# One-hots of the matrix build: five VectorE instructions a job become two, and one of the four lane one-hots goes to ScalarE

## Chip, core and metric

The kernel runs on one core of one Trainium2 chip. The metric is the time of one execution on the device in microseconds; the times before are the median of three runs. The trace is of one further execution, taken by the hardware profiler.

## What is computed

A chain of four graph layers on 6250 nodes of 48 features and 200000 edges (src, dst), with a residual and a layer norm after each:

```python
edge_index = jnp.stack([src, dst])
x = _layernorm(x + _L0_gnn_ref(x, edge_index, w_rel1, w_root1, b1, w_rel2, w_root2, b2))
x = _layernorm(x + _L1_gnn_ref(x, edge_index))               # 5 steps of a normalized sum over edges
x = _layernorm(x + _L2_gnn_ref(x, edge_weight, src, dst))    # 10 steps of a weighted sum over edges
x = _layernorm(x + _L3_gnn_ref(x, edge_index, edge_attr_40, edge_weight, node_type_119, node_vec, ...))
```

Each of the 17 sums over edges in the first three layers is of the form `segment_sum(w * x[src], dst)`, the same src and dst each time, so it is a product of x with a fixed matrix of 6250 by 6250: C, the number of edges from a source to a destination, or W, the sum of their weights. The edges come sorted by dst.

## The kernel before

The kernel builds C and W once, as dense matrices in device memory, and then makes the 17 sums as matrix products ("passes"): it loads W or C piece by piece (L616, L627 on SyncE) and multiplies on TensorE (L1159). A last stage goes over the edges again for the fourth layer. The change is in the build.

The build takes the destinations in 784 windows of 8. The edges of a window lie together in the sorted list and are cut into jobs of up to 128 edges; how many jobs a window gets (CAP) is fixed ahead: 60 for the first, then fewer and fewer, with 261 windows of three jobs, 362 of two and three of one; 2458 jobs in all. The edges of a job lie on the 128 partitions. For a job, VectorE (`one_hots`) writes two kinds of one-hot rows for each edge:

- OH_D, 392 columns: 49 tiles of source nodes by the 8 destinations of the window, a one where the edge's (tile, destination) is (L1387);
- OH_S, 4 x 128 columns: the edge's source lane within the tile, once as a one (L1388) and three times (L1390) scaled by one of three bf16 parts that make up the edge's weight exactly.

TensorE then adds OH_S[0]^T x OH_D to the window's bank of counts (L1068) and the three others to its bank of weights (L1070). Windows take turns over three pairs of banks (SLOTS). When a window's jobs are done (semaphore s_jobs), ScalarE copies the two banks into the stage of a unit of 14 windows (`evict`: counts as bf16 at L921, weights as float at L922; s_evict). SyncE stores each full unit to device memory (L592, L593); there are two stages (s_store). One unit later ScalarE goes over the unit's counts in two big activations that sum Relu(count - 255) (`look_over`, L907): a sum over 0 says that some count may be over 256, and so not exact in bf16, and the passes then take another path.

The order of the work is written out by hand, engine by engine, with semaphores between. VectorE runs through the jobs; job j uses buffer j % NB of the one-hots and waits for TensorE to be done with job j - NB (NB = 4). Every 128 jobs (a batch; 20 in all) it computes the keys of the next batch (`key_rows`, L1360 to L1367) and its weight parts (`weight_parts`, L1374 to L1379) from edge records that GpSimd has gathered (L763), TensorE has turned (L1055, L1056) and ScalarE has copied to `cols` (`take_columns`, L897). ScalarE also issues 35 DMAs that fill scratch memory, one every 20 windows.

```python
        v.tensor_scalar(OH_S[u][:, 0, :], iota_b, cols[b][:, 1, c], None, ALU.is_equal)
        for m in range(3):
            ins = v.tensor_scalar(OH_S[u][:, 1 + m, :], iota_b, cols[b][:, 1, c], cols[b][:, 2 + m, c], ALU.is_equal, ALU.mult)
```

Behind the last one-hot VectorE splits a table in three bf16 parts (L1408 to L1413), SyncE stores it (L602), and VectorE checks the counts (L1418 to L1425) and goes on at L1429.

Of the kernel before, what the change touches and what calls it, by code (L numbers as in the profile page):

```python
# [17 lines left out]
P = 128  # L18
TILES = -(-N_NODES // P)
# [13 lines left out]
UNIT = 112  # L33
UPH = HALF // UNIT
MU = TILES * P // UNIT
WIN = 8
WINDOWS = TILES * P // WIN
WPU = UNIT // WIN
WCOLS = TILES * WIN
HB, LB = 25, 32  # L40
FINE = 16
SLOTS = 3
NB = 4
PART = 256
CODE_BITS = 13

# [18 lines left out]
MAX_COUNT = 256.0  # L65
# [70 lines left out]
def gnn_kernel(nc, x, src, dst, edge_attr, edge_weight, node_type, node_vec,  # L136
# [3 lines left out]
    with ctx:  # L140
        def sb(name, shape, dt=F32):
            return ctx.enter_context(nc.sbuf_tensor(name, shape, dt))

        def sem(name):
            return ctx.enter_context(nc.semaphore(name))
# [55 lines left out]
        lanef = sb("lanef", [P, 1])  # L201
        IS = [sb(f"IS{u}", [P, GRP], I32) for u in range(UNR)]
        JS = [sb(f"JS{u}", [P, GRP], I32) for u in range(RING)]
        over = sb("over", [P, 2 * MU])
        limit = sb("limit", [P, 1])
        bad = sb("bad", [P, 2])
        next_i = sb("next_i", [P, 1], I32)
        next_f = sb("next_f", [P, 1])
# [84 lines left out]
        at = 0  # L293
        stageW = [carve(TILES * UNIT, of=slots).rearrange("p (t n) -> p t n", n=UNIT) for _ in range(2)]
        stageC = [carve(TILES * UNIT // 2, BF16, slots).rearrange("p (t n) -> p t n", n=UNIT) for _ in range(2)]
        OH_S = [carve(4 * P // 2, BF16, slots).rearrange("p (k n) -> p k n", k=4) for _ in range(NB)]
        OH_D = [carve(WCOLS // 2, BF16, slots) for _ in range(NB)]
        fetched = [carve(2 * P, I32, slots).rearrange("p (e k) -> p e k", k=2) for _ in range(2)]
        cols = [carve(5 * P, of=slots).rearrange("p (k n) -> p k n", k=5) for _ in range(2)]
        ints = [carve(P, I32, slots) for _ in range(4)]  # L300
        keyed = [carve(2 * P, of=slots).rearrange("p (k n) -> p k n", k=2) for _ in range(2)]
        wpart = carve(P // 2, BF16, slots)
# [95 lines left out]
        s_jobs = sem("s_jobs")  # L398
        s_evict = sem("s_evict")
        s_store = [sem(f"s_store{u}") for u in range(2)]  # L400
        s_over = sem("s_over")
        s_slow_dve = sem("s_slow_dve")
        s_slow_blank = sem("s_slow_blank")
        s_slow_zero = sem("s_slow_zero")
# [320 lines left out]
        def _(g):  # L725
# [29 lines left out]
            st.done(g.tensor_copy(iota_w, iota_j))  # L755
            st.done(g.tensor_copy(before_s, before[:, 0:LB]))
            st.done(g.memset(ones_s, 1.0))
            st.done(g.memset(limit[:, :], 1.0 - MAX_COUNT))
# [97 lines left out]
        def _(act):  # L856
# [39 lines left out]
                    act.wait_ge(s_onehot, P * (b - 1))  # L896
                act.copy(cols[b % 2][:, 0:3, :], bank[6 + b % 2][:, 0:3 * P].rearrange("p (k n) -> p k n", k=3)).then_inc(s_cols, 1)  # L897

            def look_over(g):


                act.wait_ge(s_evict, WPU * (g + 1))
                if g:
                    act.wait_ge(s_over, g)
                for k, t in enumerate((slice(0, TILES // 2), slice(TILES // 2, TILES))):
                    to = (B, Fb[1])[k][:, :, :].rearrange("p t d -> p (t d)").bitcast(BF16)[:, 0:(t.stop - t.start) * UNIT].rearrange("p (t n) -> p t n", n=UNIT)
                    ins = act.activation(to, stageC[g % 2][:, t, :], ACT.Relu, bias=limit[:, :], accum_out=over[:, 2 * g + k:2 * g + k + 1])  # L907
                ins.then_inc(s_over, 1)

            def evict(w):  # L910


                g, wi = divmod(w, WPU)
                if wi == 0 and g >= 2:
                    act.wait_ge(s_store[g % 2], 32 * (g // 2))
                    act.wait_ge(s_over, g - 1)
                if wi == 2 and g >= 1:
                    look_over(g - 1)
                act.wait_ge(s_jobs, FIRST_JOB[w + 1])
                two = [ps[:, (2 * (w % SLOTS) + k) * 512:(2 * (w % SLOTS) + k) * 512 + WCOLS].rearrange("p (t n) -> p t n", n=WIN) for k in range(2)]  # L920
                act.copy(stageC[g % 2][:, :, wi * WIN:(wi + 1) * WIN], two[1])  # L921
                act.copy(stageW[g % 2][:, :, wi * WIN:(wi + 1) * WIN], two[0]).then_inc(s_evict, 1)  # L922

            take_columns(0)
            taken_batches, pieces = 1, 0
            for w in range(WINDOWS):
                while taken_batches < BATCHES and FIRST_JOB[w] > P * (taken_batches - 1) + 20:
                    take_columns(taken_batches)
                    taken_batches += 1
                evict(w)  # L930
                if w >= 8 and w % 20 == 0 and pieces < SCRATCH_DMAS:
                    scratch_piece(pieces)
                    pieces += 1
            look_over(MU - 1)
# [71 lines left out]
        def _(pe):  # L1006
# [52 lines left out]
            for j, (w, k) in enumerate(JOBS):  # L1059
                if j % P == 16 and j // P + 1 < BATCHES:  # L1060
                    turn(j // P + 1)
                u = j % NB
                if k == 0 and w >= SLOTS:
                    pe.wait_ge(s_evict, w - SLOTS + 1)
                pe.wait_ge(s_onehot, j + 1)
                oW, oC = (bank[2 * (w % SLOTS) + m][:, 0:WCOLS] for m in range(2))
                edge = dict(start=k == 0, stop=k == CAP[w] - 1)
                nc.tensor.matmul(oC, OH_S[u][:, 0, :], OH_D[u], **edge)  # L1068
                for m in range(3):
                    ins = nc.tensor.matmul(oW, OH_S[u][:, 1 + m, :], OH_D[u], start=k == 0 and m == 0, stop=k == CAP[w] - 1 and m == 2)  # L1070
                ins.then_inc(s_jobs, 1)


# [176 lines left out]
        def _(v):  # L1250
# [130 lines left out]
            def one_hots(j):  # L1381


                u, c, b = j % NB, slice(j % P, j % P + 1), j // P % 2
                if j >= NB:
                    v.wait_ge(s_jobs, j - NB + 1)
                v.tensor_scalar(OH_D[u], iota_w, cols[b][:, 0, c], None, ALU.is_equal)  # L1387
                v.tensor_scalar(OH_S[u][:, 0, :], iota_b, cols[b][:, 1, c], None, ALU.is_equal)  # L1388
                for m in range(3):
                    ins = v.tensor_scalar(OH_S[u][:, 1 + m, :], iota_b, cols[b][:, 1, c], cols[b][:, 2 + m, c], ALU.is_equal, ALU.mult)  # L1390
                ins.then_inc(s_onehot, 1)

            key_rows(0)
            weight_parts(0)
            for j in range(N_JOBS):
# [17 lines left out]
            v.tensor_copy(stab3[:, :, 2, :], stab).then_inc(s_stab, 1)  # L1413


            v.wait_ge(s_over, MU)
            v.wait_ge(s_evict, WINDOWS)
            st.done(v.tensor_reduce(bad[:, 1:2], over[:, :], AX, ALU.max))  # L1418
            st.done(v.tensor_scalar(bad[:, 1:2], bad[:, 1:2], 0.0, None, ALU.is_gt))
            st.done(v.tensor_tensor(bad[:, 0:1], bad[:, 0:1], bad[:, 1:2], ALU.max))  # L1420
            v.tensor_copy(cols[0][:, 0, 0:D], bad[:, 0:1].to_broadcast([P, D])).then_inc(s_large, 1)
            v.wait_ge(s_largeT, 1)
# [424 lines left out]
```

## Time and profile before

| | |
|---|---|
| median of three runs | 11201.05 us (11200.25 to 11210.21) |
| the profiled execution, its time | 11202.72 us |
| its span in the trace | 11200.9 us |
| busy in the span | PE 8675.0 (77%), DVE 5129.7 (46%), POOL 3427.2 (31%), ACT 1832.3 (16%) |
| mean granted TensorE clock | 0.861 of 2.4 GHz |

PE is TensorE's matmuls, PEld its weight loads, DVE VectorE, ACT ScalarE, POOL GpSimd, SP SyncE; a q behind a name is that engine's DMA queue or sequencer. The busy shares are means over stages with different limits: the build lies between about 260 and 2945 us of the span, the passes from about 3060 to 8920, and the edge stage behind them. So a stage is read from stretches of its own.

### The profile page before, as it was taken

How to read it: one execution, taken by the hardware profiler on the slowest of the kernel's cores; microseconds unless marked ns; L12 is line 12 of the kernel's file. 1: busy time of each engine (PE TensorE's matmuls, PEld its weight loads, DVE VectorE, ACT ScalarE, POOL GpSimd, SP SyncE). 2: the span in 40 equal slices, each digit the busy share in tenths (PEclk: the TensorE clock that was granted, in tenths of full speed). 3: DMA queues.
4: the chain of work that ended last, by engine and by line, in shares of the span. 5: the costliest groups of instructions: out<-in, count | busy, mean ns of one | idle time of the engine just before them, and what ended most of it. 6: DMA issues, size and time to landing. Idle time of an engine off the chain costs nothing.

```text
span 11200.9 us, 159673 instructions
## 1 busy us (share of the span) xinstructions
PE 8675.0 (77%) x51313; PEld 4312.1 (38%) x51313; DVE 5129.7 (46%) x17441; ACT 1832.3 (16%) x2970; POOL 3427.2 (31%) x3526
## 2 busy tenths in 40 slices
PE   5777777777688999799999999999888745555553
PEld 5222222222354555433333333333333244444443
DVE  4999999999755444300000000000000145555555
ACT  0012333455300000011111011010000011111111
POOL 1111111100000000054545454543000077777774
PEclk6999999999789999899999999999999955555555
DMA  1022322344478999899999999999999933333334
GB/s 25 18 87 121 137 107 111 131 169 164 142 267 310 365 365 356 289 390 385 392 385 391 389 388 389 388 389 397 410 410 410 345 64 62 63 63 62 63 62 42
DMA packets 1500023, 2660.88 MB, mean 238 GB/s; under 512 B 567637, under 2 KB 949749, under 8 KB 1478583
## 3 DMA queue, kind: packets, MB, share of 16 engines
q1 hardware_dynamic: 1380535, 2467.16, 60.1%
q0 software_dynamic: 111680, 114.40, 5.2%
q10 hardware_dynamic: 7536, 76.01, 1.7%
q8 instruction: 131, 2.15, 0.1%
q14 instruction: 141, 1.16, 0.0%
HBM read 2330.11 MB, written 359.04 MB: 240 GB/s over the span
## 4 chain that ended last, share of the span: by engine, by line
SPq 35%; DVE 26%; PE 16%; POOL 14%; issue 7%; DMA 1%; POOLq 0%; ACT 0%; DVEq 0%; ACTq 0%
SPq L627 27%; DVE slots L1390 15%; POOL slots L763 14%; PE ps L1159 13%; SPq L616 7%; DVE slots L1387 5%; DVE slots L1388 4%; PE ps L1035 1%; PE ps L1169 1%; DMA slots<-W_d 0%; PE ps L1109 0%; DVE ST L1638 0%; DMA slots<-hv_d,JS 0%; SPq L533 0%; PE ps L1104 0%
## 5 line engine op out<-in xcount | busy, mean ns | idle before, releaser
L1159 PE MATMUL ps<-slots,F 128*49 128x448 f32 x13720 | 3197.2, 561 | 321.0 <-DMA slots<-W_d 320.3
L817 POOL DMA_INDIRECT coef_d<-work,IS x1568 | 1518.2, 968 | 3721.6 <-DVE work L1629 3269.2
L763 POOL DMA_INDIRECT slots<-hv_d,JS x1664 | 1623.5, 976 | 1710.9 <-DVE JS L1751 1204.5
L1390 DVE TENSOR_SCALAR slots<-side,slots 128x128 bf16<-128x128 bf16 x7374 | 1952.6, 347 | 0.0
L1159 PEld LDWEIGHTS ps<-slots,F 128*49 128x49 f32 x13720 | 1007.8, 127 | 2237.8 <-issue 2208.6
L1070 PE MATMUL ps<-slots 128*128 128x392 bf16 x7374 | 1653.5, 334 | 0.0
L1159 PE MATMUL ps<-slots 128*49 128x448 bf16 x14406 | 1389.0, 354 | 62.6 <-DVEq L1743 41.5
L1245 PE MATMUL ps<-slots 128*128 128x49 f32 x3328 | 757.5, 415 | 778.2 <-DVE slots L1775 778.2
L1068 PE MATMUL ps<-slots 128*128 128x392 bf16 x2458 | 836.2, 340 | 618.9 <-DVE slots L1390 571.9
L1638 DVE COPY ST<-ps 49x448 f32<-49x448 f32 x238 | 149.3, 627 | 2422.7 <-PE ps L1159 2415.5
L1245 PEld LDWEIGHTS ps<-slots 128*128 128x128 f32 x3328 | 724.9, 330 | 821.6 <-issue 821.6
L1159 PEld LDWEIGHTS ps<-slots 128*49 128x49 bf16 x14406 | 790.4, 105 | 644.2 <-issue 72.2
L1626 DVE COPY IS<-srcT 128x8 int32 x196 | 33.7, 172 | 1927.7 <-PE ps L1139 1385.7
L1387 DVE TENSOR_SCALAR slots<-side,slots 128x392 bf16<-128x392 bf16 x2458 | 870.2, 354 | 0.7
L1070 PEld LDWEIGHTS ps<-slots 128*128 128x128 bf16 x7374 | 727.1, 99 | 359.7 <-issue 27.4
L763 POOL DMA_INDIRECT slots<-rec_d,slots x160 | 172.6, 1079 | 2210.9 <-PE ps L1056 1941.9
L1068 PEld LDWEIGHTS ps<-slots 128*128 128x128 bf16 x2458 | 236.7, 96 | 1538.5 <-DVE slots L1390 996.4
L1388 DVE TENSOR_SCALAR slots<-side,slots 128x128 bf16<-128x128 bf16 x2458 | 705.1, 287 | 0.0
L974 ACT COPY ST<-ps 49x448 f32<-49x448 f32 x238 | 125.3, 526 | 3432.0 <-PE ps L1159 3432.0
L921 ACT CAST slots<-ps 128x392 bf16<-128x392 f32 x784 | 382.9, 488 | 1731.6 <-PE ps L1070 1731.5
L1001 ACT CAST slots<-ps 128x1024 bf16<-128x1024 f32 x208 | 210.5, 1012 | 1715.9 <-PE ps L1231 1715.9
L1784 DVE TENSOR_TENSOR slots<-slots,ps 128x49 f32 x832 | 171.5, 206 | 538.5 <-DVE slots L1784 464.2
(275 smaller groups left out, 6058.5 us busy)
## 6 DMA issues: line engine op xcount, KB each, us to landing
slots<-W_d SPq DMA_DIRECT2D x980, 1568.0 KB, 19.0
slots<-Cb_d SPq DMA_DIRECT2D x686, 784.0 KB, 6.6
W_d<-slots SPq DMA_DIRECT2D x56, 2744.0 KB, 8.0
Cb_d<-slots SPq DMA_DIRECT2D x56, 1372.0 KB, 12.3
coef_d<-TMP ACTq DMA_DIRECT2D x8, 5355.0 KB, 16.4
slots<-coef_d SPq DMA_DIRECT2D x208, 204.0 KB, 2.6
work<-ea_d SPq DMA_DIRECT2D x196, 160.0 KB, 15.5
ea_d<-in_edge_attr ACTq DMA_DIRECT2D x25, 1250.0 KB, 6.0
```

Source lines behind the costliest of these rows:

```text
L616: sp.dma_start(EA[:, q, :, :], ea_d[ds((k * BG_GRP + q) * (GRP * P), GRP * P), :] .rearrange("(c p) r -> p c r", p=P)).then_inc(s_ea[q], 16)
L627: sp.dma_start(to[:, c * CH * HALF:(c + 1) * CH * HALF].rearrange("p (u n) -> p u n", u=UPH), quarters[ds(UPH * (2 * j + h), UPH), :, c * ...
L763: return g.indirect_dma_start(out=to, out_offset=None, in_=table, in_offset=bass.IndirectOffsetOnAxis(ap=index, axis=0))
L817: g.indirect_dma_start(out=coef_d[:, :], out_offset=bass.IndirectOffsetOnAxis(ap=IS[q][:, c:c + 1], axis=0), in_=CO[:, q, c, :], in_offset ...
L921: act.copy(stageC[g % 2][:, :, wi * WIN:(wi + 1) * WIN], two[1])
L1068: nc.tensor.matmul(oC, OH_S[u][:, 0, :], OH_D[u], **edge)
L1070: ins = nc.tensor.matmul(oW, OH_S[u][:, 1 + m, :], OH_D[u], start=k == 0 and m == 0, stop=k == CAP[w] - 1 and m == 2)
L1159: ins = nc.tensor.matmul(part[h][o:o + D1, 0:HALF].rearrange("p (u n) -> p u n", u=UPH), FP[parity][:, m % 3, t, 0:D1] if bf16 else Fb[par ...
L1245: ins = nc.tensor.matmul(bank[u][:, c // 2 * D1:(c // 2 + 1) * D1], LANE[u][:, c * P:(c + 1) * P], MSG[u][:, c, :], start=c % 2 == 0, stop ...
L1387: v.tensor_scalar(OH_D[u], iota_w, cols[b][:, 0, c], None, ALU.is_equal)
L1388: v.tensor_scalar(OH_S[u][:, 0, :], iota_b, cols[b][:, 1, c], None, ALU.is_equal)
L1390: ins = v.tensor_scalar(OH_S[u][:, 1 + m, :], iota_b, cols[b][:, 1, c], cols[b][:, 2 + m, c], ALU.is_equal, ALU.mult)
```

## The change

Eight buffers of one-hots take the place of four; they lie in two tensors (B, Fb[1]) that look_over wrote to. VectorE now writes three of the four lane one-hots of a job in a single scalar_tensor_tensor, 3 x 128 columns, with the factors of three neighbouring columns of `cols`: the first and second weight part, and a constant one. ScalarE makes the third from the plain one-hot, by a copy scaled with the third part, and a new semaphore (s_third) tells TensorE, which takes that matmul last. These copies stand in ScalarE's program ahead of the evictions, up to six jobs past the window's end. The eviction of counts becomes a Relu with a row sum; look_over goes, and the check at the end is that no row's sum over a window's 392 counts is over 256.

```diff
-NB = 4
+NB = 8
...
-        cols = [carve(5 * P, of=slots).rearrange("p (k n) -> p k n", k=5) for _ in range(2)]
+        cols = [carve(6 * P, of=slots).rearrange("p (k n) -> p k n", k=6) for _ in range(2)]
...
+        in_B = B[:, :, :].rearrange("p t d -> p (t d)").bitcast(BF16)
+        in_F = Fb[1][:, :, :].rearrange("p t d -> p (t d)").bitcast(BF16)
+        OH_S = [in_B[:, n * 4 * P:(n + 1) * 4 * P].rearrange("p (k n) -> p k n", k=4) for n in range(NB)]
+        OH_D = [in_F[:, n * WCOLS:(n + 1) * WCOLS] for n in range(NB)]
+        THIRD, FIRST, SECOND, ONE = range(4)
...
-            def look_over(g):
-
-
-                act.wait_ge(s_evict, WPU * (g + 1))
-                if g:
-                    act.wait_ge(s_over, g)
...
-                    ins = act.activation(to, stageC[g % 2][:, t, :], ACT.Relu, bias=limit[:, :], accum_out=over[:, 2 * g + k:2 * g + k + 1])
-                ins.then_inc(s_over, 1)
+            def third_part(j):
+
+
+                u, c, b = j % NB, slice(j % P, j % P + 1), j // P % 2
+                act.wait_ge(s_onehot, j + 1)
+                act.activation(OH_S[u][:, THIRD, :], OH_S[u][:, ONE, :], ACT.Copy, scale=cols[b][:, 2 + THIRD, c]).then_inc(s_third, 1)
...
-                    act.wait_ge(s_over, g - 1)
-                if wi == 2 and g >= 1:
-                    look_over(g - 1)
...
-                act.copy(stageC[g % 2][:, :, wi * WIN:(wi + 1) * WIN], two[1])
+                act.activation(stageC[g % 2][:, :, wi * WIN:(wi + 1) * WIN], two[1], ACT.Relu, accum_out=sums[:, w:w + 1])
...
+                while thirds < min(N_JOBS, FIRST_JOB[w + 1] + NB - 2):
+                    third_part(thirds)
+                    thirds += 1
                 evict(w)
...
-                nc.tensor.matmul(oC, OH_S[u][:, 0, :], OH_D[u], **edge)
-                for m in range(3):
-                    ins = nc.tensor.matmul(oW, OH_S[u][:, 1 + m, :], OH_D[u], start=k == 0 and m == 0, stop=k == CAP[w] - 1 and m == 2)
+                nc.tensor.matmul(oC, OH_S[u][:, ONE, :], OH_D[u], **edge)
+                for n, m in enumerate((FIRST, SECOND, THIRD)):
+                    if m == THIRD:
+                        pe.wait_ge(s_third, j + 1)
+                    ins = nc.tensor.matmul(oW, OH_S[u][:, m, :], OH_D[u], start=k == 0 and n == 0, stop=k == CAP[w] - 1 and n == 2)
...
-                v.tensor_scalar(OH_S[u][:, 0, :], iota_b, cols[b][:, 1, c], None, ALU.is_equal)
-                for m in range(3):
-                    ins = v.tensor_scalar(OH_S[u][:, 1 + m, :], iota_b, cols[b][:, 1, c], cols[b][:, 2 + m, c], ALU.is_equal, ALU.mult)
-                ins.then_inc(s_onehot, 1)
-
+                which = slice(FIRST, ONE + 1)
+                v.scalar_tensor_tensor(OH_S[u][:, which, :], iota_b.unsqueeze(1).to_broadcast([P, 3, P]), cols[b][:, 1, c],
+                                       cols[b][:, 2 + FIRST:3 + ONE, c].to_broadcast([P, 3, P]), ALU.is_equal, ALU.mult).then_inc(s_onehot, 1)
...
+            for c in cols:
+                v.memset(c[:, 2 + ONE, :], 1.0)
...
-            v.wait_ge(s_over, MU)
             v.wait_ge(s_evict, WINDOWS)
-            st.done(v.tensor_reduce(bad[:, 1:2], over[:, :], AX, ALU.max))
-            st.done(v.tensor_scalar(bad[:, 1:2], bad[:, 1:2], 0.0, None, ALU.is_gt))
+            st.done(v.tensor_reduce(bad[:, 1:2], sums, AX, ALU.max))
+            st.done(v.tensor_scalar(bad[:, 1:2], bad[:, 1:2], MAX_COUNT, None, ALU.is_gt))
```

In the order of instructions the change shows at two places. The first is ScalarE's program among the windows of two jobs, around the last of a unit's windows; before (L921 and L922 are the evictions, L907 is look_over, L888 a scratch DMA):

```order
L921 CAST slots<-ps 128x49x8 [waits s_jobs,s_over,s_store0]
L922 COPY slots<-ps 128x49x8
L921 CAST slots<-ps 128x49x8 [waits s_jobs]
L922 COPY slots<-ps 128x49x8
L907 ACTIVATE B,over<-slots,limit 128x2688 [waits s_over,s_evict]
L907 ACTIVATE F,over<-slots,limit 128x2800
```

And with the change (L905 is third_part, L915 and L916 are the evictions, L889 a scratch DMA):

```order
L905 ACTIVATE B<-B,slots 128x128 [waits s_onehot] x2
L915 ACTIVATE slots<-ps 128x49x8 [waits s_jobs,s_store0]
L916 COPY slots<-ps 128x49x8
L905 ACTIVATE B<-B,slots 128x128 [waits s_onehot] x2
L915 ACTIVATE slots<-ps 128x49x8 [waits s_jobs]
L916 COPY slots<-ps 128x49x8
```

Two copies, each with a wait for VectorE, now stand ahead of each window's pair of evictions, and the two big activations are gone.

The second is TensorE's program at the first job of a window; before (a job is one row of L1068 and one of L1070):

```order
L1068 MATMUL ps<-slots 128x392 [waits s_onehot,s_evict]
L1070 MATMUL ps<-slots 128x392 x3
L1068 MATMUL ps<-slots 128x392 [waits s_onehot]
L1070 MATMUL ps<-slots 128x392 x3
```

With the change a job is three rows:

```order
L1064 MATMUL ps<-F1,B 128x392 [waits s_onehot,s_evict]
L1068 MATMUL ps<-F1,B 128x392 x2
L1068 MATMUL ps<-F1,B 128x392 [waits s_third]
L1064 MATMUL ps<-F1,B 128x392 [waits s_onehot]
```

The last matmul of each job waits a second time, now for ScalarE; the number of matmuls is the same.

## Rows read from the trace of the kernel before

**Rows 1.** The page's chain that ended last, by line, as shares of the span.

```profile
SPq L627 27%; DVE slots L1390 15%; POOL slots L763 14%; PE ps L1159 13%; SPq L616 7%; DVE slots L1387 5%; DVE slots L1388 4%; PE ps L1035 1%; PE ps L1169 1%; DMA slots<-W_d 0%; PE ps L1109 0%; DVE ST L1638 0%; DMA slots<-hv_d,JS 0%; SPq L533 0%; PE ps L1104 0%
```

**Rows 2.** Stretches: busy us and count of each engine, granted clock, DMA share, GB/s.

```profile
262.00:2945.00 2683.00, 2073.34 (x9883) 793.31 (x9884) 2676.59 (x12547) 960.28 (x1803) 257.58 (x240) 0.98 0.29 117
2945.00:2982.00 37.00, 1.76 (x9) 0.53 (x6) 11.30 (x17) 8.67 (x11) 0.00 (x0) 0.58 1.16 170
```

**Rows 3.** Groups in the build: busy us, mean ns, idle before and its releasers.

```profile
L1068 PE MATMUL ps<-slots 128*128 128x392 bf16 x2458 | 836.2, 340 | 618.9 <-DVE slots L1390 571.9 <-ACT slots L922 12.0
...
L921 ACT CAST slots<-ps 128x392 bf16<-128x392 f32 x784 | 382.9, 488 | 1731.6 <-PE ps L1070 1731.5
```

**Rows 4.** Timeline of VectorE, two-job windows: start us, us, instruction.

```profile
2476.20 0.33 DVE L1387 TENSOR_SCALAR slots<-side,slots 128x392 bf16<-128x392 bf16 x1
2476.43 0.26 DVE L1388 TENSOR_SCALAR slots<-side,slots 128x128 bf16<-128x128 bf16 x1
2476.59 0.77 DVE L1390 TENSOR_SCALAR slots<-side,slots 128x128 bf16<-128x128 bf16 x3
2477.26 0.33 DVE L1387 TENSOR_SCALAR slots<-side,slots 128x392 bf16<-128x392 bf16 x1
```

**Rows 5.** VectorE, two-tensor operations elsewhere: groups by shape, then the timeline.

```profile
L1768 DVE TENSOR_TENSOR slots<-ps,slots 128x384 f32<-128x384 f32 x416 | 212.6, 553 | 361.4 <-PE ps L1240 352.7 <-DMA slots<-hv_d,JS 8.7
...
L1775 DVE TENSOR_TENSOR slots<-slots 128x384 f32<-128x384 f32 x208 | 114.4, 550 | 0.0
...
L1508 DVE SCALAR_TENSOR_TENSOR edge<-ewT,TMP 128x1568 f32<-128x1568 f32 x1 | 2.3, 2270 | 1.7 <-ACT ewT L977 1.7
...
9007.40 1.02 DVE L1768 TENSOR_TENSOR slots<-ps,slots 128x384 f32<-128x384 f32 x2 [1.62 <-PE ps L1240]
```

**Rows 6.** Timeline of TensorE behind a stall.

```profile
2473.71 0.34 PE L1068 MATMUL ps<-slots 128*128 128x392 bf16 x1 [0.78 <-ACT slots L922]
...
2474.39 0.33 PE L1068 MATMUL ps<-slots 128*128 128x392 bf16 x1
...
2475.38 0.33 PE L1068 MATMUL ps<-slots 128*128 128x392 bf16 x1 [0.17 <-DVE slots L1390]
```

**Rows 7.** Groups of ScalarE by shape.

```profile
L998 ACT CAST slots<-slots 128x1024 bf16<-128x1024 f32 x208 | 218.0, 1048 | 54.9 <-DVE slots L1757 54.9
L1001 ACT CAST slots<-ps 128x1024 bf16<-128x1024 f32 x208 | 210.5, 1012 | 1715.9 <-PE ps L1231 1715.9
...
L965 ACT ACTIVATE work<-ps,eb_t 96x512 f32<-96x512 f32 x196 | 133.9, 683 | 728.6 <-PE ps L1133 728.6
...
L962 ACT COPY work<-ps 80x512 f32<-80x512 f32 x196 | 114.1, 582 | 1182.3 <-PE ps L1127 1182.3
...
L965 ACT ACT_TABLE_LOAD x21 | 26.9, 1283 | 0.4
```

**Rows 8.** Timeline of ScalarE behind a unit's end.

```profile
2593.57 0.20 ACT L907 ACTIVATION_READ_ACCUMULATOR F<-slots,limit 128x1 f32 x1
2593.66 0.48 ACT L921 CAST slots<-ps 128x392 bf16<-128x392 f32 x1
2594.02 0.50 ACT L922 COPY slots<-ps 128x392 f32<-128x392 f32 x1
...
2594.40 0.51 ACT L921 CAST slots<-ps 128x392 bf16<-128x392 f32 x1
```

**Rows 9.** The page's DMA issues: KB each, median us to landing.

```profile
W_d<-slots SPq DMA_DIRECT2D x56, 2744.0 KB, 8.0
Cb_d<-slots SPq DMA_DIRECT2D x56, 1372.0 KB, 12.3
```

**Rows 10.** Timeline behind the last one-hot.

```profile
2945.47 1.86 DVE L1408 CAST TMP<-work 128x1568 bf16<-128x1568 f32 x1
...
2954.77 13.86 SPq L602 DMA_DIRECT2D stab_d<-TMP  x1
...
2981.55 0.81 DVE L1429 MEMSET work<- 49x896 f32 x1 [24.82 <-DMA stab_d<-TMP]
```

More of the change, by code:

```diff
@@ L203, in gnn_kernel @@
         JS = [sb(f"JS{u}", [P, GRP], I32) for u in range(RING)]
-        over = sb("over", [P, 2 * MU])
-        limit = sb("limit", [P, 1])
         bad = sb("bad", [P, 2])
@@ L295, in gnn_kernel @@
         stageC = [carve(TILES * UNIT // 2, BF16, slots).rearrange("p (t n) -> p t n", n=UNIT) for _ in range(2)]
-        OH_S = [carve(4 * P // 2, BF16, slots).rearrange("p (k n) -> p k n", k=4) for _ in range(NB)]
-        OH_D = [carve(WCOLS // 2, BF16, slots) for _ in range(NB)]
+        sums = carve(WINDOWS, of=slots)
         fetched = [carve(2 * P, I32, slots).rearrange("p (e k) -> p e k", k=2) for _ in range(2)]
-        cols = [carve(5 * P, of=slots).rearrange("p (k n) -> p k n", k=5) for _ in range(2)]
+        cols = [carve(6 * P, of=slots).rearrange("p (k n) -> p k n", k=6) for _ in range(2)]
         ints = [carve(P, I32, slots) for _ in range(4)]
@@ L400, in gnn_kernel @@
         s_store = [sem(f"s_store{u}") for u in range(2)]
-        s_over = sem("s_over")
+        s_third = sem("s_third")
         s_slow_dve = sem("s_slow_dve")
@@ L757, in _ @@
             st.done(g.memset(ones_s, 1.0))
-            st.done(g.memset(limit[:, :], 1.0 - MAX_COUNT))
             st.done(g.tensor_copy(ident_bf[:, :], ident[:, :]))
@@ L897, in take_columns @@
                 act.copy(cols[b % 2][:, 0:3, :], bank[6 + b % 2][:, 0:3 * P].rearrange("p (k n) -> p k n", k=3)).then_inc(s_cols, 1)
-            def look_over(g):
-                act.wait_ge(s_evict, WPU * (g + 1))
-                if g:
-                    act.wait_ge(s_over, g)
-                for k, t in enumerate((slice(0, TILES // 2), slice(TILES // 2, TILES))):
-                    to = (B, Fb[1])[k][:, :, :].rearrange("p t d -> p (t d)").bitcast(BF16)[:, 0:(t.stop - t.start) * UNIT].rearrange("p (t n) -> p t n", n=UNIT)
-                    ins = act.activation(to, stageC[g % 2][:, t, :], ACT.Relu, bias=limit[:, :], accum_out=over[:, 2 * g + k:2 * g + k + 1])
-                ins.then_inc(s_over, 1)
+            def third_part(j):
+                u, c, b = j % NB, slice(j % P, j % P + 1), j // P % 2
+                act.wait_ge(s_onehot, j + 1)
+                act.activation(OH_S[u][:, THIRD, :], OH_S[u][:, ONE, :], ACT.Copy, scale=cols[b][:, 2 + THIRD, c]).then_inc(s_third, 1)
             def evict(w):
@@ L915, in evict @@
                     act.wait_ge(s_store[g % 2], 32 * (g // 2))
-                    act.wait_ge(s_over, g - 1)
-                if wi == 2 and g >= 1:
-                    look_over(g - 1)
                 act.wait_ge(s_jobs, FIRST_JOB[w + 1])
                 two = [ps[:, (2 * (w % SLOTS) + k) * 512:(2 * (w % SLOTS) + k) * 512 + WCOLS].rearrange("p (t n) -> p t n", n=WIN) for k in range(2)]
-                act.copy(stageC[g % 2][:, :, wi * WIN:(wi + 1) * WIN], two[1])
+                act.activation(stageC[g % 2][:, :, wi * WIN:(wi + 1) * WIN], two[1], ACT.Relu, accum_out=sums[:, w:w + 1])
                 act.copy(stageW[g % 2][:, :, wi * WIN:(wi + 1) * WIN], two[0]).then_inc(s_evict, 1)
             take_columns(0)
-            taken_batches, pieces = 1, 0
+            taken_batches, pieces, thirds = 1, 0, 0
             for w in range(WINDOWS):
@@ L933, in _ @@
                     pieces += 1
-            look_over(MU - 1)
             assert taken_batches == BATCHES and pieces == SCRATCH_DMAS, (taken_batches, pieces)
```

## Prediction, made before the change was run

> **What bounds the kernel now.** I read the chain of work that ended last first. Most of it is the matrix passes, but three of its entries are the one-hot instructions of VectorE: L1390 15%, L1387 5%, L1388 4%, together 24% of the span [rows 1]. So the build of the matrices holds about 2,690 us of the end time, and the change touches the build alone. The stretch view gives each engine's share of it: from 262 to 2945 us VectorE is busy for 2676.59 of 2683.00 us, TensorE for 2073, ScalarE for 960, GpSimd for 258; the granted clock of TensorE is 0.98, its upper level of 2.4 GHz [rows 2]. The instruction groups say who waits: TensorE idles 571.9 us ahead of a job's first matmul for the one-hots of L1390, ScalarE 1731.6 us ahead of an eviction for the matmuls [rows 3]. Nothing else is full: VectorE's queue sets the time of every job.
>
> The time of a job is read from starts, not from durations, since successive VectorE instructions overlap. In the timeline L1387 lasts 0.33 us but L1388 starts 0.23 us after it; L1388's successor starts 0.16 us later; the three of L1390 take 0.67 us to the next L1387 [rows 4]. That is 1.06 us for a job. 2458 jobs make 2605.5 us; the stretch from the first L1387 to the work behind the last is 2683.5 us (261.94 to 2945.47), so the 20 batches' key rows and weight parts put some 78 us between them.
>
> **The change, part by part.** *VectorE* loses four of five instructions of a job and gets one scalar_tensor_tensor over 3 x 128 = 384 columns. The destination one-hot stays: 0.23 us. The new instruction is not in the trace. Its nearest rows are two-tensor operations of the same 128x384 size: 550 ns for L1775, and L1768 lasts 553 with the second of two ending 1.02 us after the first began, so one starts 0.467 us after the other [rows 5]. These have no per-partition scalar; the new one has one. Its price is read from L1390 against L1388: the same shape, two such scalars against one, 0.223 against 0.16 us, so 0.06 us [rows 4]. I take 0.467 + 0.06 = 0.527 us. The low end is 0.467, if the scalar's fetch is hidden. The high end comes from the scalar_tensor_tensor L1508, 2270 ns for 1568 columns, 1.45 ns each [rows 5]: 384 x 1.45 = 557 ns, plus a whole step of L1388, 0.16 us, for its start, gives 0.72. L1508 writes every third word, the new one writes densely, so I stay near L1775 and L1768, which write densely. A job then takes VectorE 0.23 + 0.527 = 0.757 us, and the build 2458 x 0.757 + 78 = 1939 us: 744 us less, if no other engine takes longer.
>
> *TensorE* has the same four matmuls a job; the last now also waits for ScalarE. Its own pace shows where it has caught up work to do: after the stall that ended at 2473.71 the next job starts at 2474.39, 0.68 us later, its wait already satisfied, while the third comes at 2475.38 because VectorE has no more [rows 6]. With one more satisfied wait I take 0.68 to 0.70 us, under 0.757. So TensorE is next in line, with 8 to 10% to spare.
>
> *ScalarE* gets 2458 scaled copies of 128 columns, and they stand in its queue ahead of the evictions, six jobs in advance. The price: a column costs (1012 - 582)/512 = 0.84 ns; a copy out of SBUF of 1024 columns takes 1048 ns, so 188 fixed; a per-partition scalar adds 683 - 582 = 101 ns [rows 7]. 188 + 108 + 101 = 397 ns; successors start 0.11 us before the end (evictions last 0.49 and start 0.38 us apart [rows 8]), so 0.29 us is its share of the queue. It is bounded by 0.40 (no overlap) above and 0.19 (no scalar) below. For a scaling the Trainium skill ("ScalarE: Activation LUTs", Rules for kernel authors) advises VectorE, not ScalarE; the trace agrees for the single instruction, 0.22 us there against 0.29 here. What counts is whose queue is full, and with the third left in VectorE's new instruction its 128 columns would add 0.13 us to every job.
>
> The eviction of counts gets a row sum, which adds the accumulator read: its successor starts 0.09 us after it [rows 8]. A window is 0.38 + 0.09 + 0.38 = 0.85 us of evictions. With two jobs (362 windows, 724 jobs) that is 0.85 + 2 x 0.29 = 1.43 us, with the scratch DMAs and column copies 1.46, against 1.51 of VectorE; with three jobs (261 windows) 1.72 against 2.27. ScalarE just fits. The two big activations of each unit go (5.2 us at a stretch); they held TensorE for 12.0 us in all [rows 3] and VectorE never, so I count nothing for them.
>
> *New waits.* Behind the wait for the one-hot on ScalarE stand that window's evictions, the column copies and the scratch DMAs. A window's eviction now comes after the third copy of the job five past its end; TensorE needs that bank three windows on, in two-job windows at the fourth job after it. So TensorE runs some four jobs behind VectorE there, and eight buffers allow that; four would not. I count nothing for it, and if the cover is gone the price is rival 2's.
>
> *DMA and GpSimd.* The 56 stores of each kind land 8.0 and 12.3 us after issue [rows 9], and a stage has one unit's time, 14 x 1.51 = 21 us at the shortest, before its reuse; the load of the engines in the build rises from 0.29 [rows 2] to about 0.4. GpSimd's 258 us fit into 1939.
>
> *The tail.* Behind the last one-hot the path is VectorE's table split from 2945.47, SyncE's 13.86 us store from 2954.77, and VectorE resumes at 2981.55 [rows 10]. The count check lies beside that store. So the missing last activations give nothing, and the longer reduction over 784 sums costs nothing.
>
> **The sum:** 11202.7 (the profiled execution, 1.7 over the median of the runs) - 744 = 10459; with a microsecond or two for filling the longer chain, 10460 us.
>
> **Rivals.** *1: the new instruction is cheaper and the bound passes on.* At 0.467 VectorE needs 0.697 a job: 2458 x 0.697 + 78 = 1791; TensorE at 0.68 and ScalarE's 1.46 in two-job windows then add some 15, which gives about 10325. For it: the two-tensor rows themselves [rows 5]. Against it: a scalar has its price in every VectorE row that differs by one. The Trainium skill ("VectorE: DVE Perf Modes", The TRN2 errata) states 58 cycles plus the columns over the mode's rate: by it a job is an estimated 0.62 us of VectorE, TensorE's 0.68 decides, and the end is near 10235. The trace differs: L1387 starts its successor after 0.23 us, not 0.16 [rows 4]. So I give that end little.
>
> *2: ScalarE decides in the two-job windows.* If its short copies do not overlap (0.40), such a window takes 0.85 + 0.80 + 0.03 = 1.68 us, 0.84 a job against VectorE's 0.757 + 0.032 of batch work: 724 x 0.05 = 37 us more, 10500. If nothing overlaps (evictions 0.49 + 0.20 + 0.50) it is 2.02 us, 160 us more there and 14 in three-job windows: 10635. For it: the margin is 3%, and every copy has a wait of its own. Against it: the evictions back to back do overlap [rows 8].
>
> *3: the new instruction is dearer.* At its high end of 0.72 it adds 0.19 x 2458 = 474 us: 10930. For it: only L1508 is the same operation on as many operands with floats. Against it: two-tensor rows of the very size.
>
> *4, the other side: function tables.* Relu and the scaled copy now alternate on ScalarE. If each change loaded a table, at 1283 ns [rows 7], a window would cost 3.42 us plus 0.29 a job; two- to seven-job windows would all go at ScalarE's pace, and the build would take some 3460 us: about 11,980. It decides from 1.7 us of extra work a window on average. Against it: Relu (L907) stands between copies in the timeline, with no load between [rows 8].
>
> *5: the change does not do what it says.* A row sum over 256 would send the kernel down its slow path, far over 12,000 us. The first window, the fullest, has room for 60 x 128 edges over 128 lanes, 60 a lane, and the padding has 176 a source: both under 256.
>
> **How the numbers follow.** Forecast (10420 to 10500): 0.50. Rival 1: 0.20. Rival 2: 0.20, of it half above 10500. Rival 3: 0.06. Rivals 4 and 5 together 0.03; 0.01 for a loss I see no place for that eats the gain. The range 10310 to 10660 holds the forecast and rivals 1 and 2 but for their outermost ends, the two ScalarE bounds among them. Under 0.2% (22 us) of difference a measurement can't tell from none; faster by more 0.96, within 0.01, slower 0.03.
>
> **What would show it.** Right: VectorE busy through the build, its two instructions starting 0.23 and 0.53 us after each other's start, TensorE waiting for VectorE or ScalarE at less than 0.1 us a job, no load of tables, the same 36 us behind the last one-hot. Wrong: idle time of VectorE ahead of L1385 (its wait for a buffer), most in windows of two jobs, would be rival 2; a job pace near 0.68 with VectorE idle rival 1; a long scalar_tensor_tensor rival 3; ACT_TABLE_LOAD in the build rival 4.

## The result and the profile after

The change makes the kernel faster: 10560.07 us in the median of four runs (10554.52 to 10562.23) against 11201.68 before, a ratio of 0.9425 (95% interval 0.9409 to 0.9441). The forecast was 10460 us. The range to 10660 held the time, but the band 10420 to 10500, to which half of the chances had gone, did not. Of the 744 us that were forecast 642 came. The profiled execution took 10561.26 us, its span is 10559.5.

The build now runs from the first L1385 at 261.47 us to 2298.34 us: 2037 us, forecast 1939. So the 98 us that are missing are missing there. First the chain that ended last, by line, as the page of the changed kernel gives it:

```profile
SPq L629 28%; POOL slots L764 23%; PE ps L1157 15%; SPq L618 8%; POOL work L764 7%; DVE B L1387 2%; PE ps L1031 1%; DVE F L1385 1%; PE ps L1167 1%; DMA slots<-W_d 1%; PE ps L1107 0%; DMA slots<-coef_d 0%; DVE ST L1636 0%; DMA slots<-hv_d,JS 0%; SPq L535 0%
```

VectorE's part (L1387 2%, L1385 1%) has all but gone from the chain, and in its place stands not TensorE or ScalarE but GpSimd's gathers: L764 is on the chain with 23% and 7%; the first holds, as before, the gathers of the last stage [rows 1]. Together they have 16% more of the span than before, some 1700 us; that is for how long GpSimd stands on the chain, and not what it costs. The stretch view of the build of the changed kernel, with the columns of [rows 2]:

```profile
262.00:2300.00 2038.00, 1820.59 (x9881) 881.82 (x9881) 1936.96 (x5174) 1553.34 (x4818) 1734.65 (x239) 0.97 0.38 154
```

And VectorE's one entry among the waits of that stretch (who waited, for whom: us in all, times, longest):

```profile
DVE slots L1358 <- DMA slots<-rec_d,slots: 94.6, 13, 10.7
```

VectorE is busy for 1937 of 2038 us. It waits 13 times, 94.6 us in all, at the first of its key rows (L1358, L1360 before) for the edge records that GpSimd gathers. GpSimd is busy for 1735 us, where it was busy for 258 [rows 2], with the same gathers. Without the wait the build is 2037 - 95 = 1942 us, 3 over the forecast.

The pace between the waits is the one forecast. VectorE's timeline (start us, us, instruction):

```profile
600.32 0.30 DVE L1385 TENSOR_SCALAR F<-side,slots 128x392 bf16<-128x392 bf16 x1
...
600.55 0.60 DVE L1387 SCALAR_TENSOR_TENSOR B<-side,slots 128x384 bf16<-128x384 bf16 x1
...
601.08 0.30 DVE L1385 TENSOR_SCALAR F<-side,slots 128x392 bf16<-128x392 bf16 x1
```

The destination one-hot starts the long instruction after 0.23 us, and that one starts the next job 0.53 us later: 0.76 us a job (forecast 0.23 and 0.527, from [rows 4, 5]). TensorE, where it has work in stock (first matmul of three jobs):

```profile
600.21 0.33 PE L1064 MATMUL ps<-F,B 128*128 128x392 bf16 x1
...
600.88 0.33 PE L1064 MATMUL ps<-F,B 128*128 128x392 bf16 x1
...
601.54 0.33 PE L1064 MATMUL ps<-F,B 128*128 128x392 bf16 x1
```

It takes 0.66 us a job, with both waits satisfied (0.68 to 0.70 was taken, from [rows 6]). ScalarE in the windows of two jobs:

```profile
2001.49 0.51 ACT L915 ACTIVATE slots<-ps 128x392 bf16<-128x392 f32 x1
...
2001.87 0.23 ACT L915 ACTIVATION_READ_ACCUMULATOR slots<-ps 128x1 f32 x1
...
2001.96 0.51 ACT L916 COPY slots<-ps 128x392 f32<-128x392 f32 x1
2002.33 0.73 ACT L905 ACTIVATE B<-B,slots 128x128 bf16<-128x128 bf16 x2
...
2002.92 0.52 ACT L915 ACTIVATE slots<-ps 128x392 bf16<-128x392 f32 x1
```

From one Relu to the next it takes 1.43 us, 0.84 of eviction and 0.59 for two scaled copies; the sum had 1.43 from [rows 7, 8], of 0.85 and 0.58. No load of a table lies between Relu and copy.

What broke the forecast is in GpSimd's timeline. One whole stretch between two key rows, 696 to 800 us:

```profile
696.49 69.07 POOL L764 DMA_INDIRECT slots<-rec_d,slots  x1 [0.30 <-issue]
765.86 0.94 POOL L764 DMA_INDIRECT slots<-rec_d,slots  x1 [0.30 <-issue]
767.10 1.02 POOL L764 DMA_INDIRECT slots<-rec_d,slots  x1 [0.30 <-issue]
768.43 1.11 POOL L764 DMA_INDIRECT slots<-rec_d,slots  x1 [0.30 <-issue]
769.85 1.22 POOL L764 DMA_INDIRECT slots<-rec_d,slots  x1 [0.30 <-issue]
771.37 20.25 POOL L764 DMA_INDIRECT slots<-rec_d,slots  x1 [0.30 <-issue]
791.92 0.94 POOL L764 DMA_INDIRECT slots<-rec_d,slots  x1 [0.30 <-issue]
793.17 0.94 POOL L764 DMA_INDIRECT slots<-rec_d,slots  x1 [0.30 <-issue]
```

And VectorE's timeline there, without its jobs: the first row of the weight parts, and the first key row behind the wait:

```profile
764.52 0.21 DVE L1372 CAST slots<-slots 128x128 bf16<-128x128 f32 x1
...
795.64 0.28 DVE L1358 TENSOR_SCALAR slots<-slots 128x128 int32<-128x128 int32 x1 [4.84 <-DMA slots<-rec_d,slots]
```

Two gathers last 69.07 and 20.25 us; the others take about 1 us, as they did before (258 us for 240). The long ones end when VectorE leaves its run of jobs: the first at 765.56, in the weight parts that VectorE began at 764.52, the second at 791.62, when VectorE had stopped to wait for just these records, until 795.64 (the wait ahead of it is 4.84 us). So one gather hangs for each run of VectorE's jobs, the next few pass, and the rest of the batch's fourteen (eight of edge records, six of node tables) are caught up while VectorE stands or computes keys. A batch has two such runs: from the key rows to the weight parts, and from there to the next key rows.

Behind the build little has changed: VectorE's table split at 2298.34, SyncE's store at 2307.54, which takes longer, and VectorE again at 2337.39, 39 us against 36 [rows 10]; from there to the end of the span it is 8222 us against 8219. VectorE's return in its timeline:

```profile
2337.39 0.81 DVE L1427 MEMSET work<- 49x896 f32 x1 [27.20 <-DMA stab_d<-TMP]
```

### The profile page after: what moved, and what is told of

It is laid out like the page before. It is cut to its first block, busy times and chain, and to the rows that moved or that the text cites. A ratio compares the mean times of both kernels' runs of the same rounds, so it can differ in the third digit from the quotient of the medians.

```text
span 10559.5 us, 155261 instructions
## 1 busy us (share of the span) xinstructions
PE 8424.6 (80%) x51313; PEld 4401.3 (42%) x51313; DVE 4386.9 (42%) x10069; ACT 2421.5 (23%) x5988; POOL 4907.8 (46%) x3525
## 4 chain that ended last, share of the span: by engine, by line
SPq 36%; POOL 30%; PE 18%; issue 8%; DVE 6%; DMA 1%; POOLq 0%; ACT 0%; DVEq 0%; ACTq 0%
SPq L629 28%; POOL slots L764 23%; PE ps L1157 15%; SPq L618 8%; POOL work L764 7%; DVE B L1387 2%; PE ps L1031 1%; DVE F L1385 1%; PE ps L1167 1%; DMA slots<-W_d 1%; PE ps L1107 0%; DMA slots<-coef_d 0%; DVE ST L1636 0%; DMA slots<-hv_d,JS 0%; SPq L535 0%
## 5 line engine op out<-in xcount | busy, mean ns | idle before, releaser
L764 POOL DMA_INDIRECT slots<-hv_d,JS x1664 | 1625.9, 977 | 1710.0 <-DVE JS L1749 1203.9
L1068 PE MATMUL ps<-F,B 128*128 128x392 bf16 x7374 | 1670.1, 333 | 20.3 <-ACT B L905 17.6
L1387 DVE SCALAR_TENSOR_TENSOR B<-side,slots 128x384 bf16<-128x384 bf16 x2458 | 1484.1, 604 | 0.0
L764 POOL DMA_INDIRECT slots<-rec_d,slots x160 | 971.9, 6074 | 284.6 <-DVE slots L1329 225.1
L905 ACT ACTIVATE B<-B,slots 128x128 bf16<-128x128 bf16 x2458 | 967.3, 404 | 493.6 <-DVE B L1387 491.2
L1064 PE MATMUL ps<-F,B 128*128 128x392 bf16 x2458 | 828.2, 337 | 206.8 <-DVE B L1387 123.3
L1068 PEld LDWEIGHTS ps<-F,B 128*128 128x128 bf16 x7374 | 728.0, 99 | 525.9 <-ACT B L905 109.8
L1385 DVE TENSOR_SCALAR F<-side,slots 128x392 bf16<-128x392 bf16 x2458 | 762.9, 310 | 0.7
L764 POOL DMA_INDIRECT work<-e_d,side x49 | 714.3, 14578 | 14.9 <-issue 14.9
L1064 PEld LDWEIGHTS ps<-F,B 128*128 128x128 bf16 x2458 | 240.3, 98 | 639.2 <-ACT slots L916 300.9
```

Of the source, the lines that this page charges most:

```text
L764: return g.indirect_dma_start(out=to, out_offset=None, in_=table, in_offset=bass.IndirectOffsetOnAxis(ap=index, axis=0))
L905: act.activation(OH_S[u][:, THIRD, :], OH_S[u][:, ONE, :], ACT.Copy, scale=cols[b][:, 2 + THIRD, c]).then_inc(s_third, 1)
L1064: nc.tensor.matmul(oC, OH_S[u][:, ONE, :], OH_D[u], **edge)
L1068: ins = nc.tensor.matmul(oW, OH_S[u][:, m, :], OH_D[u], start=k == 0 and n == 0, stop=k == CAP[w] - 1 and n == 2)
L1387: v.scalar_tensor_tensor(OH_S[u][:, which, :], iota_b.unsqueeze(1).to_broadcast([P, 3, P]), cols[b][:, 1, c], cols[b][:, 2 + FIRST:3 + ONE ...
```

## Experiments

Theory P: the two instructions that VectorE now alternates keep GpSimd from its work on SBUF for as long as a run of jobs lasts; the records come late; that is the 95 us. Rival Q: the gathers suffer from the faster pace, from ScalarE's traffic or from the denser stores, and VectorE's instruction doesn't matter. The chips differ by up to 0.2% (the kernel before took 11226.51, 11211.31 and 11211.52 us beside the three sets of runs), so ratios to the kernel before are compared; 0.001 is 11 us.

**The instruction undone (e1).** Three single instructions stand for the long one; the third one-hot stays on ScalarE.

```diff
-                which = slice(FIRST, ONE + 1)
-                v.scalar_tensor_tensor(OH_S[u][:, which, :], ...).then_inc(s_onehot, 1)
+                v.tensor_scalar(OH_S[u][:, FIRST, :], iota_b, cols[b][:, 1, c], cols[b][:, 2 + FIRST, c], ALU.is_equal, ALU.mult)
+                v.tensor_scalar(OH_S[u][:, SECOND, :], iota_b, cols[b][:, 1, c], cols[b][:, 2 + SECOND, c], ALU.is_equal, ALU.mult)
+                v.tensor_scalar(OH_S[u][:, ONE, :], iota_b, cols[b][:, 1, c], None, ALU.is_equal).then_inc(s_onehot, 1)
```

> The scalar_tensor_tensor is undone alone: VectorE writes the plain one-hot and the first and second part with three tensor_scalar instructions; the third stays on ScalarE, eight buffers, row sums. Theory P (the missing 100 us are GpSimd's: its record gathers get stuck while VectorE runs jobs with an instruction of two SBUF tensors, and VectorE then waits for records at its key rows): gathers back at about 1.05 us each, no wait for records, a job 0.23 + 0.22 + 0.22 + 0.16 = 0.83 us, time 11203 - (2683 - 2458 x 0.83 - 78) = about 10640. Rival Q (the gathers suffer from the faster pace of the build, from ScalarE's added traffic or from the denser stores, whatever VectorE's instruction): gathers stay at several us in the mean, the wait stays near 95 us, about 10735.

Measured: 10685.28 us, ratio 0.9519 (0.9503 to 0.9534), which is 10663 on the first chip. The groups of its gathers in the build (busy us, mean ns, idle before):

```profile
L764 POOL DMA_INDIRECT slots<-rec_d,slots x147 | 148.5, 1010 | 1541.3 <-PE ps L1052 1501.4 <-issue 39.9
L764 POOL DMA_INDIRECT work<-in_L_gnn_emb,side x49 | 51.1, 1043 | 14.9 <-issue 14.9
L764 POOL DMA_INDIRECT work<-e_d,side x49 | 48.1, 982 | 14.9 <-issue 14.9
```

All gathers are back at 1 us, and VectorE's one wait for records in the build is the 5 us at its start. A job takes 0.84 us from start to start, not the 0.83 of the expectation; over 2458 jobs that is the 23 us between 10663 and 10640. ScalarE's copies, the row sums and the eight buffers are all still there, so none of them holds GpSimd. What e1 leaves of Q is the pace, as its jobs are slower than the change's 0.76; e2 has that pace again.

**One SBUF tensor instead of two (e2).** The compared lane numbers come from PSUM. To free a bank for them, the transposes of the records share one bank in place of two. The copy in PSUM is float32 where the one in SBUF is bf16, so the place and the type change together.

```diff
-                o = bank[6 + b % 2]
+                o = bank[6]
...
+            iota_p = bank[7][:, 0:P]
+            st.done(v.tensor_copy(iota_p, iota_b))
...
-                v.scalar_tensor_tensor(OH_S[u][:, which, :], iota_b.unsqueeze(1).to_broadcast([P, 3, P]), cols[b][:, 1, c],
+                v.scalar_tensor_tensor(OH_S[u][:, which, :], iota_p.unsqueeze(1).to_broadcast([P, 3, P]), cols[b][:, 1, c],
```

> The lane numbers that the scalar_tensor_tensor compares are read from PSUM (a bank freed by giving the batch's transposes one bank for two), so that it has one SBUF tensor instead of two; all else as in the change. Theory P: gathers at about 1 us, no wait for records, the same 0.76 us a job: about 10460, the prediction's sum. If two SBUF tensors are not the reason (rival Q), the gathers and the 95 us stay: about 10560. If PSUM makes the instruction dearer, the time rises by 25 us for each 0.01 us.

Measured: 10473.55 us, ratio 0.9329 (0.9313 to 0.9345), 1% better than the change; on the first chip's scale 10450, 10 under the forecast, which lies inside the interval (10432 to 10468). Its record gathers (busy us, mean ns, idle):

```profile
L764 POOL DMA_INDIRECT slots<-rec_d,slots x148 | 158.5, 1071 | 1347.6 <-PE ps L1052 1307.4 <-issue 40.2
```

And VectorE's timeline in e2:

```profile
1000.43 0.30 DVE L1385 TENSOR_SCALAR F<-side,slots 128x392 bf16<-128x392 bf16 x1
1000.66 0.60 DVE L1387 SCALAR_TENSOR_TENSOR B<-ps,slots 128x384 bf16<-128x384 f32 x1
1001.19 0.30 DVE L1385 TENSOR_SCALAR F<-side,slots 128x392 bf16<-128x392 bf16 x1
```

The long instruction costs the same 0.53 us with one operand in PSUM, and the gathers take 1.07 us. With the pace of the change and free gathers, the last of Q falls: it is the instruction. The shared bank was not run by itself; in the change TensorE turns records at 704.9 and at 811.0 us, and the gather from 771.37 to 791.62 hung with no transpose beside it. So the sum of the prediction was right for a kernel in which GpSimd gets through.

**A pause every 16 jobs (e3).**

```diff
+                if j % 16 == 0 and j:
+                    v.wait_ge(s_onehot, j)
```

> VectorE waits once every 16 jobs for the end of its own last one-hot before it goes on; nothing else differs from the change. 153 such waits cost some 0.1 us each, 15 us in all. Theory P, if any moment without a VectorE instruction sets a stuck gather free: no gather longer than 16 jobs (12 us), the wait for records goes from 95 us to under 10: about 10480. If so short a pause does not free it, the gathers stay at up to 70 us: about 10575. Rival Q also says 10575.

Measured: 10515.19 us, ratio 0.9367 (0.9351 to 0.9383), between the two numbers. GpSimd's timeline:

```profile
1424.38 8.07 POOL L764 DMA_INDIRECT slots<-rec_d,slots  x1 [0.30 <-issue]
1432.75 0.94 POOL L764 DMA_INDIRECT slots<-rec_d,slots  x1 [0.30 <-issue]
1434.00 1.12 POOL L764 DMA_INDIRECT slots<-rec_d,slots  x1 [0.30 <-issue]
1435.43 1.22 POOL L764 DMA_INDIRECT work<-in_L_gnn_emb,side  x1 [0.31 <-issue]
1436.95 8.07 POOL L764 DMA_INDIRECT work<-e_d,side  x1 [0.30 <-issue]
```

Each pause frees the hung gather; three pass, and the next one hangs until the next pause, 12.57 us from end to end, the time of 16 jobs and a pause. VectorE no longer waits for records (5.8 us, at the start). The pauses are dearer than forecast: e3 lies 0.0038 or 43 us over e2, 0.28 us for each of 153, where the expectation had 0.1 us each. The traces say where it goes. The step over a pause takes 0.946 us in the median against 0.761 between other jobs, as successive instructions no longer overlap there: 28 us. 62 destination one-hots last over 0.4 us (15 in e2), each beside a gather, some 10 us more:

```profile
1433.27 0.52 DVE L1387 TENSOR_SCALAR F<-side,slots 128x392 bf16<-128x392 bf16 x1
```

And the long instruction follows a destination one-hot after 0.232 us against 0.229 in e2, 7 us over all jobs.

**The other instruction from PSUM (e7).** The long instruction keeps two SBUF tensors; the destination one-hot reads its numbers from PSUM, as float32 again, and the transposes share one bank as in e2.

```diff
-                v.tensor_scalar(OH_D[u], iota_w, cols[b][:, 0, c], None, ALU.is_equal)
+                v.tensor_scalar(OH_D[u], iota_p, cols[b][:, 0, c], None, ALU.is_equal)
```

> The reverse of e2_psum: the scalar_tensor_tensor keeps its two SBUF tensors, and the destination one-hot reads its 392 numbers from PSUM. That makes it an instruction that leaves the second SBUF read free, and dearer (about 0.53 us), so that the time is no gain: a job about 1.06 us, about the kernel before. The question is the gathers. If the two instructions hold GpSimd off only together, with no free moment from one to the next, all gathers are back near 1 us. If the scalar_tensor_tensor alone does it, gathers of 20 us and more remain.

Measured, one run: 11208.18 us, as the kernel before. Its record gathers:

```profile
L764 POOL DMA_INDIRECT slots<-rec_d,slots x148 | 164.8, 1114 | 1969.0 <-PE ps L1052 1928.8 <-issue 40.2
```

And VectorE's timeline in e7:

```profile
1000.00 0.61 DVE L1387 SCALAR_TENSOR_TENSOR B<-side,slots 128x384 bf16<-128x384 bf16 x1
1000.53 0.62 DVE L1385 TENSOR_SCALAR F<-ps,slots 128x392 bf16<-128x392 f32 x1
1001.07 0.61 DVE L1387 SCALAR_TENSOR_TENSOR B<-side,slots 128x384 bf16<-128x384 bf16 x1
```

The gathers pass at 1.11 us beside a VectorE without a gap. So two SBUF tensors in the long instruction are not enough, and single-tensor instructions among themselves do not hold the gathers either (e1, and the kernel before). Every run in which they hang has both kinds in turn, all operands in SBUF. A run of long instructions alone was not made; and in e7 the destination one-hot takes 0.53 us in place of 0.23, so the place, the type and the longer time of its operand are not told apart.

**Fewer gathers in the build (e5).** The 98 gathers of the node tables are issued ahead of the first batch.

```diff
+            g.wait_ge(s_nodes, 64)
+            g.wait_ge(s_e2d, 16)
+            for t in range(TILES):
+                gather(stab[:, t, :], emb[:, :], zi[:, t:t + 1]).then_inc(s_gat, 16)
+                gather(dtab[:, t, 0:G], e2_d[:, :], zi[:, t:t + 1]).then_inc(s_gat, 16)
             g.wait_ge(s_rows, 1)
```

> GpSimd's 98 gathers of the node tables, six a batch in the change, are issued ahead of the first batch instead, in the time in which GpSimd waits for the record rows; nothing else differs from the change. Theory P (each uninterrupted run of two-SBUF-tensor jobs holds one gather until it ends; VectorE then waits while GpSimd catches up with the gathers left): eight gathers a batch are left in place of fourteen, two of them held, and the four to six free ones before and between the runs nearly suffice: gathers of 20 and 70 us stay, the wait for records falls from 95 us to under 40, time 60 to 90 us under the change. If instead the held gather alone decides, whatever stands behind it, the wait stays near 95 and the time is the change's.

The change itself ran beside it, unedited (e0):

> The change itself again, unedited, beside the next three on one chip, so that they are compared with it as well as with the kernel before. Every theory: ratio to the kernel before 0.9425 again, within 0.002.

Measured: 10475.89 us, ratio 0.9344 (0.9328 to 0.9359); e0 10575.13 us and 0.9432 (0.9416 to 0.9447). So the edit gives 99 us of the 103 that VectorE waits in e0, more than the 60 to 90 expected. GpSimd's timeline in e5, the gathers of one batch:

```profile
1390.28 59.91 POOL L764 DMA_INDIRECT slots<-rec_d,slots  x1 [12.42 <-PE ps L1049]
1450.49 0.94 POOL L764 DMA_INDIRECT slots<-rec_d,slots  x1 [0.30 <-issue]
...
1454.49 1.21 POOL L764 DMA_INDIRECT slots<-rec_d,slots  x1 [0.31 <-issue]
1456.01 20.65 POOL L764 DMA_INDIRECT slots<-rec_d,slots  x1 [0.30 <-issue]
1476.96 0.94 POOL L764 DMA_INDIRECT slots<-rec_d,slots  x1 [0.30 <-issue]
1478.21 0.96 POOL L764 DMA_INDIRECT slots<-rec_d,slots  x1 [0.30 <-issue]
```

The long gathers are still there, now 59.91 and 20.65 us, but the eighth and last record gather of the batch ends at 1479.17, and GpSimd then waits for TensorE (12.52 us). The hanging costs nothing by itself; it cost where it made the records late.

**Four buffers (e4, e9).** e4 is the change with NB = 4; e9 is e2 with NB = 4.

> Four buffers of one-hots instead of eight; nothing else differs from the change (the third parts then run two jobs past a window's end instead of six). The prediction said that TensorE runs some four jobs behind VectorE in two-job windows and that four buffers would not allow it: VectorE then waits for buffers, most there, and the time rises by 40 to 150 us, to 10600 to 10710. If ScalarE's lead of two jobs shortens TensorE's lag as well, it stays at about 10560.

Measured: 10544.67 us, ratio 0.9393 (0.9377 to 0.9408): not slower, but 0.0032 under the change's 0.9425. VectorE's waits in its build:

```profile
DVE slots L1358 <- DMA slots<-rec_d,slots: 54.1, 9, 10.3
...
DVE F L1385 <- PE ps L1068: 3.1, 9, 0.5
```

Only 3.1 us go to waits for a buffer. The wait for records is 54.1 us in place of some 100, and the timelines of e4 show why: a wait for a buffer is a pause as in e3. One of them, VectorE's row between two of GpSimd:

```profile
788.39 1.22 POOL L764 DMA_INDIRECT work<-e_d,side  x1 [0.30 <-issue]
789.86 0.35 DVE L1385 TENSOR_SCALAR F<-side,slots 128x392 bf16<-128x392 bf16 x1 [0.30 <-PE ps L1068]
...
792.62 66.77 POOL L764 DMA_INDIRECT slots<-rec_d,slots  x1 [0.30 <-issue]
```

In the eight batches with such a pause the first gather to hang is the eighth or ninth behind the key rows and lasts 64 to 67 us; in seven of the nine others it is the fifth and lasts 69. So fewer gathers are left when VectorE comes for its records. e9 takes the gathers out of the question:

> e2_psum with four buffers in place of eight, so that GpSimd's gathers do not hide what the buffers do. If the four buffers cost what e4_nb4's trace shows (VectorE waits some 3 us for buffers in all), the ratio is e2_psum's 0.933 within 0.001. If the eight buffers carry the gain, as the prediction held for two-job windows, it is 0.937 or more.

Measured: 10455.5 us, ratio 0.9326 (0.9312 to 0.9341), that of e2. The eight buffers carry none of the gain.

**The third one-hot back on VectorE (e6).** As e2, with a long instruction of 512 columns, no copies on ScalarE and no wait for them.

```diff
-                which = slice(FIRST, ONE + 1)
+                which = slice(THIRD, ONE + 1)
...
-                    if m == THIRD:
-                        pe.wait_ge(s_third, j + 1)
...
-                    third_part(thirds)
```

> As e2_psum, but VectorE's instruction writes all four lane one-hots (512 columns) and ScalarE none; TensorE's wait for the third part is gone. This prices moving the third one-hot to ScalarE. The prediction: 128 columns more are 0.13 us a job, 0.89 us, with VectorE still the bound: 2458 x 0.13 = 320 us over e2_psum. If ScalarE or TensorE had been the bound in e2_psum, it costs less, down to 150 us.

Measured: 10796.42 us, ratio 0.963 (0.9614 to 0.9646), 0.0301 or 337 us over e2. In VectorE's timeline the long instruction takes 0.66 us to the next start in place of 0.53:

```profile
1001.49 0.31 DVE L1382 TENSOR_SCALAR F<-side,slots 128x392 bf16<-128x392 bf16 x1
1001.71 0.74 DVE L1384 SCALAR_TENSOR_TENSOR B<-ps,slots 128x512 bf16<-128x512 f32 x1
1002.37 0.31 DVE L1382 TENSOR_SCALAR F<-side,slots 128x392 bf16<-128x392 bf16 x1
```

**Both remedies (e8).** e2 and e5 together.

> e2_psum and e5_emb together: lane numbers from PSUM, and the table gathers ahead of the batches. Each alone took away the wait for records, so together there is nothing left to take: the time of e2_psum, ratio to the kernel before about 0.933, at best 6 us better for the first wait of VectorE. If e2_psum and e5_emb had removed different costs, the gains would add, to a ratio near 0.924.

Measured: 10457.9 us, ratio 0.9326 (0.9314 to 0.9339). The gains don't add: both remove the one wait. This, e9 and e2 (0.9329) can't be told apart and are the best versions that were run, 1% under the change; e9 does it with four buffers.

## Why the prediction came out as it did

- *VectorE bounds the build, and the new instruction takes 0.527 us:* right. The trace has 0.23 and 0.53 us, the build without the wait 1942 us against 1939. The price came from the nearest two-tensor rows and the difference of one scalar [rows 4, 5]. Rivals 1 and 3, which lay to both sides of it, are out.
- *TensorE next, at 0.68 to 0.70:* right in its place, 0.66 measured; no loss.
- *ScalarE just fits, 1.43 us a window of two:* right. Rival 2 is out: VectorE stood 0.7 us in all ahead of L1385, though TensorE waited for evictions. e6 prices the move of the third one-hot at 337 us, forecast 320.
- *Four buffers would not do:* wrong. With four, VectorE waits 3.1 us in all. ScalarE's lead over a window's end is NB - 2 jobs, so with four buffers it is two jobs in place of six, evictions come earlier and TensorE lags less: in the two-job windows a job's first matmul starts 2.70 us behind its long VectorE instruction in the change, 3.6 jobs (the median; the step had some four), and 0.89 us or 1.2 jobs in e4. The step took the lag that eight buffers make as given.
- *"GpSimd's 258 us fit into 1939":* wrong, and 95 of the 100 us between forecast and time. The 258 us were taken as a sum of work that keeps its price beside another VectorE. It became 1735 us, and VectorE's key rows waited 95 us for it. GpSimd was not named among the engines that could become late, and no rival had it. That the range held the time was luck in this: its upper part stood there for ScalarE's bounds, not for this. The trace of before had a sign of the dependence (VectorE's key rows wait for these gathers, L1360) but none of the price, since there VectorE's jobs held only instructions with one tensor.
- *The tail is unchanged:* right but for the 3 us at the store. Rivals 4 and 5 are out: no table load between the build's evictions, and the passes run as before.

The Trainium skill ("SBUF — State Buffer", Who interferes with whom) says that VectorE and GpSimd share a pair of SBUF ports; that a VectorE instruction with two SBUF inputs contends there with a GpSimd instruction that reads SBUF, and one in a two-port mode with GpSimd at large; and that the pair is locked, so that whoever issues first holds it for its whole instruction while the other waits in full. The runs agree that VectorE's instructions and their operands decide: taking one operand of either instruction out of SBUF frees the gathers (e2, e7). The ports themselves are in no trace. The runs differ in how long it lasts: a gather hung for 69.07 us, the time of some 180 VectorE instructions, and not for one. And one-tensor instructions among themselves, or either kind in turn with one that has an operand in PSUM, let gathers pass at 1.0 to 1.1 us (e1, e2, e7). So here the gathers hang where the two kinds alternate, all in SBUF and without a pause.

What stays open: why three or four gathers pass after each pause, each a little longer (0.94, 1.02, 1.11, 1.22 us), before one hangs for the rest of the run; and whether in e2 and e7 it is the place of the operand or its type, float32 in place of bf16, that frees them.

## What to carry to other kernels

When VectorE's instructions change, the work of GpSimd beside it must be priced anew, above all gathers that it issues itself; look who waits for them, and how much later they may come. Before VectorE alternates an instruction of two SBUF tensors with fast one-tensor ones, see whether an operand can lie in PSUM: for the long instruction it cost nothing (0.53 us both ways) and was worth 1%, for the destination one-hot it cost the whole gain (0.53 us in place of 0.23, e7). A step's duration taken from start to start, and the price of an operand from two rows that differ in just that, gave the time of an instruction that was not in the trace within 0.01 us.

## What was not expected of the hardware

A gather of GpSimd, 0.94 us alone, hung for up to 71 us beside VectorE's alternation of a tensor_scalar and a scalar_tensor_tensor of two SBUF tensors, and ended with the run. A single wait of VectorE for its own last result freed it (e3). The same two instructions with one operand in PSUM, whichever, as float32, let it through at about 1.1 us.
